# Stage 3 of a decoder kernel: heads laid out in 32-row blocks, matmuls of two and four heads issued side by side, and one pipeline across batches

### What does this kernel compute?

```python
def _mask(t):
    i = jnp.arange(t)[:, None]
    j = jnp.arange(t)[None, :]
    return ((j <= i) & (j >= i - WINDOW)).astype(jnp.float32)      # WINDOW = 128

def _genetic_fitness(g):
    dot = jnp.einsum('bhid,bhjd->bhij', g, g)
    nrm = jnp.linalg.norm(g, axis=-1)
    corr = dot / (nrm[..., :, None] * nrm[..., None, :] + 1e-08)
    ...
    corr = (corr * m + 1.0) / 2.0
    denom = jnp.mean(corr, axis=3) + 0.5
    sum_inv = jnp.sum(1.0 / denom, axis=2, keepdims=True)
    gene_fitness = 1.0 / (denom * sum_inv)
    weighted = corr * gene_fitness[..., None]
    return jax.nn.softmax(weighted * m + (1.0 - m) * NEG, axis=-1)

g = x @ Wg.T + bg            # then 16 heads of 16
v = x @ Wv.T + bv
out = einsum('bhij,bhjd->bhid', _genetic_fitness(g), v)
return out @ Wo.T + bo
```

### Which lines change?

- A unit step now holds two heads: 32 steps a batch. Each head has its own block of 32 rows in `unit` and `eT` (16 rows of the unit vector, one of the log length), so dots contract 16 rows, and two heads use different row blocks. The log lengths are broadcast by a 17-row product.
- The products with V run for four heads in turn, each into 32 rows of the bank. A column of ones in V makes the softmax sums. Probabilities are turned without being divided; the sums go through DRAM, are inverted, are read back spread over rows, and GpSimd multiplies the output by them.
- The eight masked copies of each half, the 64 inverse sums and the 64 scalings of probabilities are gone. `accum_out` of the exponentials is gone.
- Dots keep two banks, one for each head of the step. Turned probabilities have one bank (two before); VectorE copies two of three steps out of it, ScalarE the third.
- Projections, unit vectors, statistics and output become items at fixed steps of one running loop, which goes on from batch to batch.

```diff
-            H, d, NA, NT, NP = 16, 16, 14, 8, 6
-            DOT_LAG, CORR_LAG, EXP_LAG = 4, 5, 12
-            TURN_LAG, COPY_LAG, VALUE_LAG = EXP_LAG + 3, EXP_LAG + 5, EXP_LAG + 7
-            U = QT * H
+            H, d, G, STEPS = 16, 16, 4, 32
+            CORRS, TANHS, PROBS = 32, 8, 8
+            EXP_LAG, TURN_LAG, COPY_LAG, VALUE_STEP, Z_STEP = 10, 11, 12, 20, 21
...
-                S, LB, TB, Z, stat = [banks[0][:], banks[1][:]], [banks[2][:], banks[6][:]], [banks[3][:], banks[4][:]], banks[5][:], banks[7][:, 0:FIT]
+                S, LB, TB, Z, J = [banks[0][:], banks[1][:]], [banks[2][:], banks[3][:]], banks[4][:], banks[5][:], [banks[6][:], banks[7][:]]
...
+                def head_rows(p, j):
+                    return 32 * (2 * (p % 2) + j)
+                def copier(s):
+                    return 0 if s % 3 == 0 else 1
...
+                AT = {0: ["t0"], 1: ["t1"], 2: ["s7"], 3: ["g0"], 4: ["E3"], 5: ["g1"], 6: ["s0"], 10: ["s1"], 14: ["s2"], 15: ["E0"], 16: ["v0"],
+                      18: ["s3"], 19: ["v1"], 21: ["E1"], 22: ["s4"], 23: ["o0"], 25: ["o1"], 26: ["s5"], 28: ["E2"], 30: ["s6"]}
...
+                        def log_norms(b, p):
...
+                            wait_positive(pe, tanh_done, b * STEPS + QT * p)
+                            for j in range(2):
+                                r = head_rows(p, j)
+                                nc.tensor.matmul(LB[j], w["l1a_pick"][r:r + d + 1, :], eT[r:r + d + 1, p // 2, :], start=True, stop=True).then_inc(lb_ready, 1)
+                        def dots(b, s):
+                            p, qt = place(s % STEPS)
+                            c0 = first_col(s)
+                            wait_positive(pe, corr_done, b * 2 * STEPS + 2 * s)
+                            for j in range(2):
+                                r = head_rows(p, j)
+                                nc.tensor.matmul(S[j][:, c0:2 * P], eT[r:r + d, p // 2, qt * P:(qt + 1) * P],
+                                                 eT[r:r + d, p // 2, (qt - 1) * P + c0:(qt + 1) * P], start=True, stop=True).then_inc(dot_ready, 1)
+                        def transposes(b, s):
+                            pe.wait_ge(exp_done, b * STEPS + s + 1)
...
+                                wait_copies(pe, b, s - 1)
+                            for j in range(2):
+                                slot = (2 * s + j) % PROBS
+                                for c in range(first_col(s), 2 * P, P):
+                                    x = 2 * P * j + c
+                                    last = nc.tensor.transpose(TB[:, x:x + P], probs[:, slot, c:c + P], L.ident)
+                            last.then_inc(probsT_ready, 1)
+                        def values(b, gr):
...
+                            for k in range(QT):
+                                n = min(2 * P, T - k * P)
+                                for i in range(4):
+                                    h = 4 * gr + i
+                                    last = nc.tensor.matmul(Z[32 * i:32 * i + 32, k * P:k * P + n], L.v[:, k, 32 * h:32 * h + 32], probsT[:, gr % 2, i, 2 * P * k:2 * P * k + n],
+                                                            start=(k == 0), stop=(k == QT - 1), skip_group_check=True)
...
+                        def iteration(b):                              # TensorE
+                            for s in range(STEPS):
+                                if s % QT == 0 and present(b, s):
+                                    log_norms(b, s // QT)
+                                if present(b, s - 1):
+                                    dots(b, s - 1)
+                                if s % 8 == VALUE_STEP % 8 and present(b, s - VALUE_STEP):
...
+                                        values(b, (s - VALUE_STEP) // 8)
...
+                                for name in AT.get(s, []):
+                                    if exists(b, name):
+                                        item(b, name)
+                                if present(b, s - TURN_LAG):
+                                    transposes(b, s - TURN_LAG)
...
+                        def iteration(b):                              # ScalarE
+                            for s in range(STEPS):
+                                if present(b, s - COPY_LAG) and copier((s - COPY_LAG) % STEPS) == 0:
+                                    copy_probsT(act, 0, b, s - COPY_LAG)
+                                if present(b, s - EXP_LAG):
+                                    exps(b, s - EXP_LAG)
+                                if present(b, s):
+                                    tanh(b, s)
...
+                        def corrs(b, s):
...
+                            dve.wait_ge(tanh_masked, b * STEPS + s + 1)
+                            wait_positive(dve, exp_done, b * STEPS + s - CORRS // 2 + 1)
+                            for j in range(2):
+                                h = 2 * p + j
+                                dve.wait_ge(dot_ready, b * 2 * STEPS + 2 * s + j + 1)
+                                nc.vector.scalar_tensor_tensor(corr[:, (2 * s + j) % CORRS, c0:2 * P], tanhs[:, (2 * s + j) % TANHS, c0:2 * P], 1.0, S[j][:, c0:2 * P],
+                                                               ALU.add, ALU.mult, accum_out=rowsum[:, h, qt:qt + 1]).then_inc(corr_done, 1)
...
+                        def iteration(b):                              # VectorE
+                            for s in range(STEPS):
+                                if present(b, s - COPY_LAG) and copier((s - COPY_LAG) % STEPS) == 1:
+                                    copy_probsT(dve, 1, b, s - COPY_LAG)
+                                if present(b, s - 2):
+                                    corrs(b, s - 2)
...
```

More of the change, by code:

```diff
@@ L1966, in windowed_attention @@
                 sem = L.sem
[L1967 to L1972, removed]
@@ new lines, in windowed_attention @@
+                norm2, ln_norm2, inv_norm, newton = (take(QT * H) for _ in range(4))
+                half_ln, rowsum, inv_denom, fit = take(QT, H), take(H, QT), take(H, QT), take(H, QT)
+                denom_sum, denom_inv, sums = take(2), take(2), take(2, 32)
+                corr, v_next = take_rest_of_odd(CORRS, 2 * P), take_rest_of_odd(QT, D)
+                sums_rows = nc.dram_tensor("l1a_sums_rows", [H, T], F32).ap()
+                inverse_rows = nc.dram_tensor("l1a_inverse_rows", [H, T], F32).ap()
@@ new lines, in place, with first_col, copies, wait_copies @@
+                def place(s):
+                    return s // QT, s % QT
+                def first_col(s):
+                    return P if s % QT == 0 else 0
+                def head_rows(p, j):
+                    return 32 * (2 * (p % 2) + j)
+                def copier(s):
+                    return 0 if s % 3 == 0 else 1
+                def copies(e, s):
+                    return sum(copier(n) == e for n in range(s + 1))
+                def wait_copies(eng, b, s):
+                    for e in range(2):
+                        n = copies(e, s) if s >= 0 else copies(e, s + STEPS) - copies(e, STEPS - 1)
+                        wait_positive(eng, probsT_copied[e], b * copies(e, STEPS - 1) + n)
@@ new lines, in windowed_attention, with number_of @@
+                order = [(-1, n) for n in ("t0", "t1", "g0", "g1", "v0", "v1", "E0", "E1", "E2", "w0")]
+                for b in range(NB + 1):
+                    order += [(b, n) for s in range(STEPS) for n in AT.get(s, []) if exists(b, n)]
+                NUMBER = {key: n for n, key in enumerate(order)}
+                BEFORE = {key: order[n - 2] for n, key in enumerate(order) if n >= 2}
+                LOOP_ITEMS = NUMBER[3, "t0"] - NUMBER[2, "t0"]
+                def number_of(b, name):
+                    return NUMBER[b, name] if isinstance(b, int) else (b - 1) * LOOP_ITEMS + NUMBER[1, name]
@@ new lines, in bank_of, with taken @@
+                def bank_of(b, name):
+                    return J[NUMBER[b if isinstance(b, int) else 1, name] % 2]
+                def taken(b, name):
+                    kind, c = name[0], int(name[1])
+                    if kind == "t":
+                        return xT_copied[c], b + 2
+                    if kind == "g":
+                        return g_made, b * 2 + c + 3
+                    if kind == "v":
+                        return v_copied, b * 2 + c + 3
+                    if kind == "E":
+                        return eT_copied[c % 2], b * 2 + c // 2 + (1 if c == 3 else 3)
+                    if kind == "o":
+                        return L.y_added, b * 2 + c - 1
+                    if kind == "s":
+                        return stat_taken, b * 8 + (0 if c == 7 else c + 1)
+                    return bias_made, 1
@@ new lines, in wait_bank @@
+                def wait_bank(eng, b, name):
+                    if isinstance(b, int):
+                        if (b, name) in BEFORE:
```

(242 more changed lines are left out.)

414 lines of the change are left out of this document (234 added, 180 removed).

### What does the profiler show before the change?

The page is one execution under the profiler, slowest core; times in us unless marked ns, Lnnn a source line. Parts: engine busy times, 40 slices in busy tenths (PEclk is TensorE's granted clock), DMA queues, the critical chain, the costliest instruction groups (busy, mean ns, idle before and its releaser), DMA issues. The chain is left out here.

```text
span 4956.6 us, 75110 instructions
## 1 busy us (share of the span) xinstructions
PE 4303.2 (87%) x20452; PEld 2628.1 (53%) x20452; DVE 2625.3 (53%) x7652; ACT 1921.4 (39%) x5069; POOL 1180.2 (24%) x2226
## 2 busy tenths in 40 slices
PE   7888888889889977888868888888789999799998
PEld 4555555544444445666645555555433333387877
DVE  4444444445455465545546666666566666343333
ACT  4333433334334331111136666666445555311111
POOL 2222222223223232323323334343300000000000
PEclk9999999999999988988989999999889999799999
DMA  1000000010000010000010000000244443100000
GB/s 59 13 13 13 13 13 13 9 55 20 16 24 24 16 45 13 13 25 13 16 38 14 13 13 14 14 14 9 100 107 115 110 107 83 31 13 25 13 25 13
DMA packets 121866, 160.62 MB, mean 32 GB/s; under 512 B 14132, under 2 KB 88628, under 8 KB 120628
## 3 DMA queue, kind: packets, MB, share of 16 engines
q1 hardware_dynamic: 121656, 158.52, 11.1%
HBM read 107.04 MB, written 50.86 MB: 32 GB/s over the span
## 5 line engine op out<-in xcount | busy, mean ns | idle before, releaser
L339 POOL TENSOR_SCALAR arena<-arena 128x512 f32<-128x512 f32 (+3 forms) x800 | 464.6, 583 | 1326.3 <-DVE arena L451 1262.1
L430 ACT ACTIVATE arena<-bank,arena 128x512 f32<-128x512 f32 (+3 forms) x768 | 439.6, 578 | 285.4 <-DVE arena L447 281.7
L447 DVE TENSOR_REDUCE arena<-bank 128x1 f32<-128x512 f32 (+3 forms) x768 | 415.3, 546 | 227.7 <-PE bank L374 138.5
L383 PE MATMUL bank<-consts,arena 128*128 128x128 f32 x2304 | 391.8, 290 | 134.7 <-DVE arena L420 99.8
L1308 DVE TENSOR_REDUCE arena<-bank 128x1 f32<-128x512 f32 x512 | 339.5, 687 | 208.6 <-PE bank L1081 203.8
L151 ACT ACTIVATE arena<-bank 128x512 f32<-128x512 f32 (+2 forms) x192 | 107.8, 562 | 840.1 <-PE bank L121 389.5
L383 PEld LDWEIGHTS bank<-consts,arena 128*128 128x128 f32 x2304 | 250.4, 143 | 304.1 <-POOL arena L339 164.2
L1235 ACT ACTIVATE arena<-bank 128x512 f32<-128x512 f32 x512 | 295.7, 597 | 289.4 <-PE bank L1092 275.4
L222 POOL TENSOR_TENSOR small<-small,consts 128x4 f32<-128x4 f32 x48 | 49.0, 1021 | 1459.2 <-DVE small L202 1459.2
L370 PE MATMUL bank<-arena 64*128 64x512 f32 (+3 forms) x1536 | 360.9, 536 | 9.5 <-ACT arena L430 7.6
L1497 PE MATMUL bank<-experts_parts 128*128 128x512 f32 x1440 | 350.8, 394 | 15.0 <-DVE experts_parts L1619 14.4
(11 more groups left out here) (244 smaller groups left out, 8121.3 us busy)
## 6 DMA issues: line engine op xcount, KB each, us to landing
tokens_after<-result SPq DMA_DIRECT2D x40, 512.0 KB, 3.2
tokens<-tokens_after SPq DMA_DIRECT2D x40, 512.0 KB, 4.1
residual<-tokens_after SPq DMA_DIRECT2D x40, 512.0 KB, 3.9
l1x_q_rows<-arena_parts SPq DMA_DIRECT2D x24, 512.0 KB, 3.8
l1x_k_rows<-arena_parts SPq DMA_DIRECT2D x24, 512.0 KB, 3.8
arena_parts<-l1x_q_rows SPq DMA_DIRECT2D x64, 192.0 KB, 4.6
arena_parts<-l1x_k_rows SPq DMA_DIRECT2D x64, 192.0 KB, 5.0
tokens<-in_x_dram SPq DMA_DIRECT2D x8, 512.0 KB, 4.2
```

Of the source, the lines that this page charges most:

```text
L339: nc.gpsimd.tensor_scalar(pr, pr, A.rinv[:, u:u + 1], 1.0, ALU.mult, ALU.mult).then_inc(A.probs_ready, 1)
L383: last = nc.tensor.transpose(A.TB[u % 2][:, k * P:(k + 1) * P], A.probs[:, u % P_SLOTS, k * P:(k + 1) * P], A.ident)
L430: nc.scalar.activation(A.probs[:, u % P_SLOTS, 0:nk], A.S[u % PAIR_BANKS][:, 0:nk], ACT.Exp, bias=A.negmax[:, u:u + 1], accum_out=A.sums[: ...
L447: nc.vector.tensor_reduce(A.negmax[:, u:u + 1], A.S[u % PAIR_BANKS][:, 0:nk], AX, ALU.max, negate=True).then_inc(A.negmax_ready, 1)
```

### How long did it take before?

| what | us |
|---|---|
| median of 3 runs | 4975.03 |
| lowest to highest | 4955.68 to 4977.13 |
| the profiled execution's own time | 4959.43 |
| its span in the trace | 4956.6 |

### Faster or slower?

New time over old: 1.0069, so slower.

| | before | after |
|---|---|---|
| median us | 4969.25 | 5000.18 |
| lowest to highest | 4950.94 to 4977.13 | 4990.0 to 5010.0 |
| ratio, 95% interval | | 1.0069 (1.0043 to 1.0095) |
| span of the profiled execution | 4956.6 | 4996.2 |
| stage 3, from its first memset to the next stage's first load | 1030.5 | 1082.8 |

The stage took 52 us more in the two traces; the other stages differ by 12.7 us the other way. The predicted time was 4905 us, with a range of 4815 to 4985.

The account below looks back on a forecast made before the run. TensorE and VectorE taking turns in stage 3 were to bound it: 67, 20 and 25 us, taken as 110 a batch; eight batches, 20 start, 45 fill and drain: about 945, 65 less. Predicted 4905 us, range 4815 to 4985.

Parts of the forecast that it names:

- The loop: Stage 3: VectorE's copy, TensorE's transposes, next dots and VectorE's multiplication wait on each other in two of three steps; 67 us.
- the clock: Stage 3 before the change: TensorE's granted clock 0.94, busy 105 of 124 us; dots and transposes priced from measured rows.
- A step of the loop: Stage 3: dots 0.66, transposes 0.77, multiplications 0.94, handovers 0.2, copy 0.62; 3.2 us, times 21.
- The whole sum: A batch of stage 3: 67 us, 20 for steps ScalarE copies, 25 exposed items and V products; 112, taken as 110.
- the lower clock: Stage 3: half-idle TensorE granted a lower clock, items waiting on top; 125 us a batch, about 5030 us; slower 0.12.
- The ends: Stage 3 outside its eight batches: some 20 us of start, 45 of net fill and drain, with four DRAM trips.
- pairs and quadruples: TensorE, stage 3: dots of two heads at once halve some 36 us a batch; V products of four leave about 9 of 29.

### Why was the prediction wrong?

1. The loop was foreseen, and it is the main reason why the change won nothing. The prediction said that TensorE and VectorE would take turns in two of three steps, since VectorE's copy stands ahead of its multiplication and both wait for TensorE. The timeline shows just that, and with those two operations exchanged and nothing else the kernel took 4804 us where the changed kernel took 5000 and the kernel before 4969. What the change takes off TensorE, VectorE and ScalarE did not shorten a batch while two of them worked in turn.

2. The step that failed is the clock. Every TensorE term of the sum was taken from rows at a granted clock of 0.94: dots of a pair 0.66 us, three and a half transposes 0.77. The stage ran at 0.66. At the lower level, 0.50, a pair took 1.22 us and four transposes 1.09; at the higher level, which is also found in the changed kernel, 0.70 and 0.63. A step of the loop was put at 3.2 us; it took 2.98 us at the higher level and 4.15 at the lower, with a small item in both. So the loop was sized about right for the clock that it assumed. The whole sum came to 110 us a batch; a full batch took 129.7, against 126.5 before, and the mean over all eight was 124.8. Over eight batches the 14.8 us between 110 and 124.8 are 118 us.

3. That the clock is a cause is shown too. With three products of 128 rows that nobody reads in half of the steps, TensorE had more to do, its clock stood at 0.84, a full batch took 115.3 us, and the kernel 4915 us, 85 less than without them. With the same products cut to 16 rows the clock was 0.68 and the kernel took 5042 us. So, as far as the added products helped by the clock alone, at least 14 of the 20 us that a full batch took beyond the sum go with it. That 4915 us lies near the predicted 4905 is no test of the sum, since this run holds the added work and its clock was still under 0.94.

4. The prediction named the lower clock as the way to the other side, with 125 us a batch and 5030 us, and the outcome came near to both; but it gave slower a chance of 0.12, and its reason, a half-idle TensorE, does not hold. TensorE was busy 79% of the time in the changed kernel. It stood at 0.94 while busy 85% before the change, at 0.72 while busy 88% with the two operations of VectorE exchanged, and at 0.68 while busy 94% when the added products contracted 16 rows. So a busier TensorE did not go with a higher clock here; in that last run the clock stood at 0.50 for 24 us in which TensorE had no gap. The two runs that differ in the rows of the added products alone gave 0.84 with 128 rows and 0.68 with 16. That points to the dots of the change, which contract 16 rows where they contracted 128, as what brought the clock down; but no run gave them back their 128 rows, and whether the 17-row log lengths, the 32-column V products or the transposes play a part was not tried. That part of the cause stays open.

5. The ends were mis-sized. The prediction took some 20 us of start and 45 us of net fill and drain, 65 in all; beside eight times 124.8 the stage of 1082.8 us has 84. The last dots are followed by 58.5 us where it was 28.1. With the 118 us of the batches this makes the 138 us by which the stage passed the forecast of 945. The whole was off by less, 95 us, in good part because the stage before was itself longer than the prediction read it, 1030.5 us and not about 1010, and the other stages took 12.7 us less.

6. What went as expected: pairs and quadruples do run at once. Dots of a pair took 0.70 us at the higher clock, where before the change those of one head took 0.60. The V products of four heads, 32 instructions, took 3.2 us at the lower clock and 1.72 at the higher; before, they kept TensorE busy 26.3 us a batch of 16 heads, or 6.6 for four, at a clock of 0.95. The Trainium skill ("TensorEngine Tiling (Array Packing)", Theoretical Speedup) gives up to 4x where the small dimension is at most 32, and with 3.8 times at the higher clock this trace agrees.

### To carry to other kernels

In a software pipeline, follow the order of the operations in one step on each engine that feeds another: an operation of an old step put ahead of one of a new step can tie two engines into taking turns, and two exchanged lines were worth 4% here. Price a narrower matmul not only by how many run at once: look whether the granted clock of the stage stays, since the other matmuls of the stage pay for it (here unchanged projections went from 8.9 to 14.6 us). When a pipeline is made to run on across batches, add its drain, which comes once, to the sum of the steps (30 us more here), and compare full batches with full batches: the first one carries less.

### What did the runs show of the hardware?

Added work made the kernel faster: three products of 128 x 128 by 256 columns in half of the steps raised the granted clock from 0.66 to 0.84 and took 85 us off. The same products with 16 rows left it at 0.68 and added 42 us (5042.33 against 5000.18), and for 24 us of that run TensorE was busy without a gap at a clock of 0.50.
